# Two stages of graph attention and graph convolution: a PSUM turn freed in two pieces, an earlier table load with more marking matmuls, and a last graph finished row by row

**Profiler page.** How to read it: one execution, slowest core, us unless ns; L and a number is a source line. 1 busy time by engine, 2 the same in 40 slices (tenths; PEclk the granted TensorE clock), 3 DMA queues, 4 the chain that set the end, 5 groups by cost and what they waited for, 6 DMA issues and landing times.

```text
span 2016.8 us, 36197 instructions
## 1 busy us (share of the span) xinstructions
PE 1992.4 (99%) x12996; PEld 1973.2 (98%) x12996; DVE 1529.2 (76%) x4398; ACT 1082.1 (54%) x2373; POOL 203.7 (10%) x425
## 2 busy tenths in 40 slices
PE   8999999999999999999999999999999999999997
PEld 8999999999999999999999999999999999999997
DVE  7777777777777767777677776777867777677777
ACT  6554655546555464555645555455464644646455
POOL 0101010110101101010010100101001010010110
PEclk9999999999999999999999999999999999999999
DMA  6110110101101001010100101001010010101100
GB/s 220 48 56 17 33 40 17 56 17 33 40 17 56 25 24 40 17 55 25 39 26 16 56 25 48 18 17 56 23 48 25 25 48 17 48 24 33 40 1 16
DMA packets 62255, 74.68 MB, mean 37 GB/s; under 512 B 3840, under 2 KB 61824, under 8 KB 61952
## 3 DMA queue, kind: packets, MB, share of 16 engines
q1 hardware_dynamic: 62080, 72.37, 11.3%
HBM read 59.77 MB, written 12.58 MB: 36 GB/s over the span
## 4 chain that ended last, share of the span: by engine, by line
PE 96%; DVE 2%; ACT 1%; issue 0%; DMA 0%; POOL 0%; DVEq 0%; ACTq 0%; POOLq 0%
PE gemm_ps L508 48%; PE ctx_ps L644 17%; PE gemm_ps L557 13%; PE turn_ps L508 7%; PE gemm_ps L562 7%; PE turn_ps L626 3%; PE turn_ps L613 1%; DVE hT L867 1%; ACT hT L749 1%; DVE small L958 0%; DVE arena L1020 0%; DVE arena L995 0%; DVE arena L1009 0%; DMA x_in<-xT_dram 0%; DVE small L962 0%
## 5 line engine op out<-in xcount | busy, mean ns | idle before, releaser
L508 PE MATMUL gemm_ps<-w_hi,hT 128*128 128x384 f32 x3072 | 843.1, 339 | 0.0
L508 PEld LDWEIGHTS gemm_ps<-w_hi,hT 128*128 128x128 f32 x3072 | 561.9, 188 | 1.0
L508 PE MATMUL gemm_ps<-w_lo,hT 128*128 128x384 f32 x1536 | 519.2, 338 | 0.0
L1148 POOL TENSOR_TENSOR small<-small,exps 128x2 f32<-128x2 f32 x192 | 142.2, 740 | 1750.9 <-DVE small L1076 714.4
L644 PE MATMUL ctx_ps<-val,probsT 128*128 128x386 f32 x1344 | 311.0, 339 | 0.0
L508 PEld LDWEIGHTS gemm_ps<-w_lo,hT 128*128 128x128 f32 x1536 | 288.9, 188 | 0.0
L731 ACT CAST proj<-gemm_ps 128x512 fp32r<-128x512 f32 x192 | 112.6, 587 | 326.8 <-PE gemm_ps L562 326.6
L557 PE MATMUL gemm_ps<-hT,w_hi 128*128 128x256 f32 x1152 | 283.5, 283 | 4.3 <-DVE w_lo L849 4.3
L557 PE MATMUL gemm_ps<-hT,w_lo 128*128 128x256 f32 x1152 | 283.2, 282 | 0.0
L726 ACT COPY gemm_ps<-bias_rows 128x384 f32<-128x384 f32 x512 | 240.5, 487 | 23.1 <-DVE val L855 18.9
L644 PEld LDWEIGHTS ctx_ps<-val,probsT 128*128 128x128 f32 x1344 | 239.3, 189 | 1.7
(11 more groups left out here) (95 smaller groups left out, 2685.5 us busy)
## 6 DMA issues: line engine op xcount, KB each, us to landing
x_in<-x_dram SPq DMA_DIRECT2D x32, 384.0 KB, 3.1
out_dram<-arena SPq DMA_DIRECT2D x32, 384.0 KB, 2.4
arena<-xT_dram SPq DMA_DIRECT2D x30, 384.0 KB, 3.2
adj<-adj_dram SPq DMA_DIRECT2D x32, 256.0 KB, 2.7
adjT<-adjT_dram SPq DMA_DIRECT2D x32, 256.0 KB, 3.0
sym<-side_dram SPq DMA_DIRECT2D x32, 256.0 KB, 3.7
x_mid<-w_dram SPq DMA_DIRECT2D x28, 192.0 KB, 2.8
arena<-w_dram SPq DMA_DIRECT2D x8, 192.0 KB, 4.6
```

Source lines behind the costliest of these rows:

```text
L508: ins = nc.tensor.matmul(out, st, mv, start=(fresh and done == 0), stop=(done == len(first + last) - 1), skip_group_check=not fresh)
L1148: gp.tensor_tensor(dst, src, exponent, ALU.pow).then_inc(pow_done, 1)
```

**Starting point.**

| | us |
|---|---|
| median of 3 executions (2018.47 to 2019.08) | 2018.86 |
| the profiled execution | 2018.51 |
| its span | 2016.8 |
| TensorE matmuls busy | 1992.4 (99%) |
| VectorE busy | 1529.2 (76%) |
| ScalarE busy | 1082.1 (54%) |
| GpSimd busy | 203.7 (10%) |

**Computes.**

```python
def _L0_gnn_ref(h, adj, W_left, W_right, W_lin, b_lin, ln_a, ln_b):     # layers 0 and 1
    for l in range(2):
        u_left = einsum('bih,bjh->bij', h, h @ W_left[l].T) / temper
        u_right = einsum('bih,bjh->bij', h, h @ W_right[l].T) / temper
        u = u_left * adj_tri + u_left * diag_mask + u_right * swapaxes(adj_tri, 1, 2)
        delta = exp(u) * adj
        attention = delta / (sum(delta, axis=2, keepdims=True) + 1e-10)
        h = relu(_layer_norm(attention @ (h @ W_lin[l].T + b_lin[l]), ln_a[l], ln_b[l]))
    return h

def _L1_gnn_ref(h, adj, Wl, bl, Ws, bs, Wr, br, ln_w, ln_b):            # layers 2 and 3
    for l in range(2):
        a = softmax(einsum('bid,bjd->bij', h, h) / temper)
        attn = a * adj / (sum(a * adj, axis=-1, keepdims=True) + 1e-10)
        ctx = (attn * upper) @ (h @ Wl[l].T + bl[l]) + diagonal(attn)[..., None] * (h @ Ws[l].T + bs[l]) \
            + (attn * lower) @ (h @ Wr[l].T + br[l])
        h = relu((ctx - mean(ctx)) / sqrt(var(ctx) + 1e-12) * ln_w[l] + ln_b[l])
    return h

x = _layernorm(x + _L0_gnn_ref(x, adj, ...), axis=-1)
x = _layernorm(x + _L1_gnn_ref(x, adj, ...), axis=-1)
```

**Patch.**

- Layer 1's turn: ScalarE copies columns 0 to 511 and 512 to 767 in two instructions, VectorE subtracts in two, and a new semaphore says that the first bank is free. The scores of layer 2 wait for that semaphore; they wait for the second high piece before their last chunk of features, and for the second low piece as before.
- The start: ScalarE's wait for the marking matmuls moves from the head of its list to its first seed, and there are 12 marking matmuls in place of 4.
- The last graph's layer 3: merge, norm, residual and statistics are done for row 0 and row 1 as separate items, the final scaling is one VectorE instruction per row in place of two on ScalarE, and each row has a store of its own.

```diff
 PROGRAM LAST, "dve" (end of the list)
-        probs/3/1 stats/3/0 merge/3/1 norm/3/1 resid/3/1 stats/3/1
+        probs/3/1 stats/3/0 merge/3/1/1 merge/3/1/2 norm/3/1/1 resid/3/1/1 stats/3/1/1 norm/3/1/2 resid/3/1/2
+        stats/3/1/2 finish/3/1/1 finish/3/1/2
 "act": finish/3/1 is taken out;  "pool":
-        merge/3/1 stats/3/1
+        merge/3/1/1 merge/3/1/2 stats/3/1/1 stats/3/1/2
+def rows_of(part):
+    return ((0, 1), (0,), (1,))[part]
...
+            def store_rows(s, i):
+                for r in range(ROWS):
+                    sp.wait_ge(y_ready[s], i + 1 + r)
+                    sp.dma_start(out_d[i, s, r], z[s][:, r, :]).then_inc(y_stored[s], 16)
...
-            for s in per:
-                store(s, PAIRS - 1)
+            store(0, PAIRS - 1)
+            store_rows(1, PAIRS - 1)
... featured_hi
                 elif k == 0:
-                    pe.wait_ge(turn_hi, TURN_HI_AT[i, (TURN, l - 1, s, 0)] + 1)
+                    pe.wait_ge(turn_hi, 2 * TURN_HI_AT[i, (TURN, l - 1, s, 0)] + 1)
+                elif k == KC - 1:
+                    pe.wait_ge(turn_hi, 2 * TURN_HI_AT[i, (TURN, l - 1, s, 0)] + 2)
... score_convolution
-                if TURN_AT[i, item]:
+                last_turn = TURNED[TURN_AT[i, item] - 1]
+                if plain(last_turn[1][1]):
+                    pe.wait_ge(first_bank_free, TURN_HI_AT[last_turn] + 1)
+                    if TURN_AT[i, item] > 1:
+                        pe.wait_ge(turn_free, TURN_AT[i, item] - 1)
+                else:
                     pe.wait_ge(turn_free, TURN_AT[i, item])
... marking matmuls
-            for b in range(GEMM_BANKS):
+            for b in range(3 * GEMM_BANKS):
-                last = nc.tensor.matmul(gemm_ps[b][:, :], zeros[:, 0:P], zeros[:, 0:BANK], start=True, stop=True)
+                last = nc.tensor.matmul(gemm_ps[b % GEMM_BANKS][:, :], zeros[:, 0:P], zeros[:, 0:BANK], start=True,
+                                        stop=True)
... ScalarE: seed, turn, head of the list
+                if SEED_AT[i, (item[0],) + item[1:]] == 0:
+                    act.wait_ge(bits_set, 2)
...
-                    nc.scalar.copy(hi, turn_ps[:, 0:KC * S]).then_inc(turn_hi, 1)
+                    for at in (slice(0, BANK), slice(BANK, KC * S)):
+                        nc.scalar.copy(hi[:, at], turn_ps[:, at]).then_inc(turn_hi, 1)
...
-            act.wait_ge(bits_set, 2)
             for i, item in PROGRAM["act"]:
... VectorE: turn, finish
-                    dve.wait_ge(turn_hi, TURN_HI_AT[i, item] + 1)
-                    vec.tensor_tensor(lo, turn_ps[:, 0:KC * S], hi, ALU.subtract).then_inc(turn_free, 1)
+                    for n, (at, free) in enumerate(((slice(0, BANK), first_bank_free), (slice(BANK, KC * S), turn_free))):
+                        dve.wait_ge(turn_hi, 2 * TURN_HI_AT[i, item] + n + 1)
+                        vec.tensor_tensor(lo[:, at], turn_ps[:, at], hi[:, at], ALU.subtract).then_inc(free, 1)
...
+                if l == 3:
+                    dve.wait_ge(pow_done, POW_AT[i, (STATS, l, s, part)] + 1)
+                    settle()
+                    for r in rows_of(part):
+                        vec.tensor_scalar(z[s][:, r, :], z[s][:, r, :], mean(s, r), col(s, ROOT + r, 1),
+                                          ALU.subtract, ALU.mult).then_inc(y_ready[s], 1)
+                    return
... merge, centre, scale_shift, relu_residual, mean_var, outer_stats: `for r in range(ROWS)` becomes
    `for r in rows_of(part)`, and the small columns are cut to the rows of the part; GpSimd's power likewise
```

More of the change, by code:

```diff
@@ L186 @@
         seed_value_self/3/1/1 seed_value_left/3/1/1 attend/3/1 seed_value_self/3/1/0 probs/3/1 value_left/3/1/0
-        value_left/3/1/1 value_self/3/1/1 value_self/3/1/0 finish/3/0 finish/3/1
+        value_left/3/1/1 value_self/3/1/1 value_self/3/1/0 finish/3/0
     """,
@@ L270 @@
 TURN_HI_AT = ordinals("act", (TURN,), lambda item: item[1] == 1)
+TURNED = list(TURN_AT)
 PROBS_AT = ordinals("act", (PROBS,))
@@ L274 @@
 VAR_AT = ordinals("dve", (CONTEXT, MERGE, STATS), lambda item: item[0] != CONTEXT or item[1] < 2)
-NB_AT = ordinals("pool", (MERGE, STATS), lambda item: item[0] == STATS or item[1] == 2)
+NB_AT = ordinals("pool", (MERGE, STATS), lambda item: item[3] == 0 and (item[0] == STATS or item[1] == 2))
 def build(nc, x_d, xT_d, adj_d, adjT_d, side_d, w_d, bias_d, lncol_d, lnrow_d, out_d):
@@ L388, in build @@
         turn_free = sem("turn_free")
+        first_bank_free = sem("first_bank_free")
         ctx_filled = sem("ctx_filled")
@@ L483, in _ @@
                     store(s, i - 1)
-            for s in per:
-                store(s, PAIRS - 1)
-            for s in per:
-                sp.wait_ge(y_stored[s], 16 * PAIRS)
+            store(0, PAIRS - 1)
+            store_rows(1, PAIRS - 1)
+            sp.wait_ge(y_stored[0], 16 * PAIRS)
+            sp.wait_ge(y_stored[1], 16 * (PAIRS + 1))
         @block.tensor
@@ L674, in _ @@
             pe.wait_ge(bits_set, 1)
-            for b in range(GEMM_BANKS):
-                zeros = hT[1][:, 0, :, :].rearrange("p k r -> p (k r)")
-                last = nc.tensor.matmul(gemm_ps[b][:, :], zeros[:, 0:P], zeros[:, 0:BANK], start=True, stop=True)
+            zeros = hT[1][:, 0, :, :].rearrange("p k r -> p (k r)")
+            for b in range(3 * GEMM_BANKS):
+                last = nc.tensor.matmul(gemm_ps[b % GEMM_BANKS][:, :], zeros[:, 0:P], zeros[:, 0:BANK], start=True,
+                                        stop=True)
             last.then_inc(bits_set, 1)
@@ L952, in mask_probs, with mean_var @@
                 step(vec.scalar_tensor_tensor(col(s, QSUM), col(s, Z), 1e-10, col(s, PDIAG), ALU.mult, ALU.add))
-            def mean_var(s, src, ready=dve_step, filled=None):
-                for r in range(ROWS):
+            def mean_var(s, src, ready=dve_step, filled=None, rows=range(ROWS)):
+                for r in rows:
                     if filled is not None:
@@ L968, in outer_stats @@
             def outer_stats(i, item):
-                _, l, s, _ = item
+                _, l, s, part = item
+                rows = rows_of(part)
                 if l == 1:
@@ L973, in outer_stats @@
                 settle()
-                mean_var(s, lambda r: z[s][:, r, :])
+                mean_var(s, lambda r: z[s][:, r, :], rows=rows)
                 settle()
-                step(vec.tensor_scalar(col(s, NMEAN), means(s), -1.0, None, ALU.mult))
-                vec.tensor_scalar(col(s, VARP), variances(s), 1e-5, None, ALU.add).then_inc(var_ready, 1)
+                if part == 0:
+                    step(vec.tensor_scalar(col(s, NMEAN), means(s), -1.0, None, ALU.mult))
+                vec.tensor_scalar(col(s, VARP + rows[0], len(rows)), variances(s)[:, rows[0]:rows[-1] + 1], 1e-5, None,
+                                  ALU.add).then_inc(var_ready, 1)
             def finish(i, item):
-                _, l, s, _ = item
+                _, l, s, part = item
+                if l == 3:
[5 more added lines that the diff above has]
+                    return
                 dve.wait_ge(pow_done, POW_AT[i, (STATS, l, s, 0)] + 1)
@@ L984, in finish, with context_read, centre @@
                                   ALU.subtract, ALU.mult).then_inc(z_ready[s][0], 1)
-            def context_read(i, item):
-                for r in range(ROWS):
+            def context_read(i, item, rows=range(ROWS)):
+                for r in rows:
                     dve.wait_ge(ctx_free[r], i * 6 + nth(item) - 1)
-            def centre(i, item, src):
+            def centre(i, item, src, rows=range(ROWS)):
                 _, l, s, _ = item
-                for r in range(ROWS):
+                for r in rows:
                     ins = vec.scalar_tensor_tensor(z[s][:, r, :], src(r), mean(s, r), ln_rows[:, l // 2, 0, :],
@@ L1007, in scale_shift @@
                 settle()
-                for r in range(ROWS):
+                for r in rows_of(item[3]):
                     step(vec.scalar_tensor_tensor(z[s][:, r, :], z[s][:, r, :], col(s, RS + r, 1), ln_rows[:, l // 2, 1, :],
@@ L1017, in relu_residual @@
                     dve.wait_ge(x_loaded[s], 16 * (i + 1))
-                for r in range(ROWS):
-                    dve.wait_ge(dve_step, done[0] - (ROWS - 1))
+                rows = rows_of(item[3])
+                for r in rows:
+                    dve.wait_ge(dve_step, done[0] - (len(rows) - 1))
                     ins = vec.scalar_tensor_tensor(z[s][:, r, :], z[s][:, r, :], 0.0, resid[:, r, :],
@@ L1059, in merge @@
             def merge(i, item):
-                _, l, s, _ = item
-                for r in range(ROWS):
+                _, l, s, part = item
+                rows = rows_of(part)
+                few = slice(rows[0], rows[-1] + 1)
+                for r in rows:
                     released(dve, i, (SELF, l, s, r))
@@ L1067, in merge @@
```

(21 more changed lines are left out.)

**Forecast.** TensorE was taken to bound the kernel, busy for 1992.4 of 2016.8 us. The terms 5.2 + 1.8 + 1.4 = 8.4 us gave 2010.5 us; the forecast was 2010.6 us, range 2008.0 to 2014.5.

**Outcome.** The kernel needs nearly the same time, 0.38% less.

| | us |
|---|---|
| changed kernel, median of 6 (2009.96 to 2011.53) | 2011.15 |
| kernel before beside it, median of 6 (2018.26 to 2019.08) | 2018.59 |
| ratio, 95% interval | 0.9962 (0.9949 to 0.9975) |
| span of the profiled execution, before and after | 2016.8 and 2009.4 |

The changed kernel is 7.4 us faster. The first two parts of its page: busy us, share of the span and instructions of each engine.

The account below looks back on a forecast made before the run.

Parts of the forecast that it names:

- The turn: Layer 2's score matmuls no longer wait for VectorE's subtraction in layer 1's turn: 14 x 0.37 = 5.2 us saved.
- The start: Before the first project: early table load (1.28 us) leaves the chain, extra marking matmuls may help; 1.8 us saved in all.
- The end: After the last matmul, 12.8 us remain: work by rows, scaling off ScalarE and a half-size last store save 1.4 us.
- 0.37 us per wait: Layer 2's first score matmul after layer 1's turn: could start near 195.60, starts at 195.97; idle time shows only 0.21.
- That the second piece costs nothing: Layer 1's turn: the second piece ends near 195.9, when the three leading matmuls per row are about done.
- the 0.15 us per engine: Layer 1's turn in pieces: an extra 0.15 us on each of ScalarE and VectorE, claimed to be hidden.
- the warm matmuls: Behind the first project: matmuls at 0.21 us instead of 0.118 cost about 1.2 us, which extra marking may give back.
- The price of the small instructions: Last graph's vector work by rows: more small instructions are the price of filling VectorE's wait; no size given.
- The slower side: Layer 1's turn: second subtraction late in every pair, new wait about 0.4 us; about 2020 us; chance of over 0.2% slower 0.03.

**Why the prediction was right, and where its terms were off.**

The kernel took 2011.15 us where 2010.6 had been forecast (2008.0 to 2014.5). **The main cause is the turn of layer 1**: with it alone changed, the kernel before took 2011.92 us against 2018.51 us, 6.6 us less, and with the turn put back alone the changed kernel took 2017.46 us.

That the total came out within 0.6 us was partly luck, since errors in the terms cancelled. The turn brought 1.4 us more than its term of 5.2. The start brought about 0.9 us less than its 1.8 and the end 0.7 us less than its 1.4. A further 0.8 us, for which there was no term, was lost again between 40 us and the last matmul; its cause is open.

**The turn, forecast 5.2 us, measured 6.6.** The mechanism was as forecast: the scores of layer 2 waited for VectorE's whole subtraction, and a bank released earlier removes all 14 waits. The first bank was free 1.31 us after ScalarE's start, where 1.32 had been worked out. The reading of 0.37 us per wait instead of the 0.21 shown as idle was right for the first matmul (0.36 us). The term was too small because the second matmul behind a wait was left out. It also starts 0.10 us late: 14 x 0.46 = 6.5 us. The reason is argued and not tested: the weight loads, which without the wait run 0.12 us ahead of their matmuls, restart together with them. That the second piece costs nothing was right too. Not foreseen was that part of the gain needs no earlier release. With two pieces but the scores still held until the second subtraction, start and end changed as well, the kernel took 2015.12 us, 3.4 us less than before, of which start and end bring about 1. VectorE starts on the first piece while ScalarE copies the second, and copy and subtraction together end after 1.64 us instead of 1.79: 14 x 0.15 = 2.1 us. The earlier release brings the other 4.0 us (2015.12 to 2011.15). The pieces also cost less than the 0.15 us per engine that had been forecast: the two ScalarE instructions together take 0.86 us, where one took 0.80, and the two VectorE instructions 1.02 us instead of 0.96. The Trainium skill, "ScalarE: Activation LUTs", section "What ACT_TABLE_LOAD costs", says that ACTIVATEs issued back to back overlap by about 93 ns. The trace is close to it: the two copies, 0.59 us for 512 columns and 0.38 us for 256, overlap by 0.11 us.

**The start, forecast 1.8 us, measured about 1 in the traces.** The whole times alone don't separate it from nothing: start and end together brought 1.0 us (ratio 0.9996, 0.9986 to 1.0005). The early table load did leave the chain: it runs at 0.80 us instead of 4.38, and the first project, the first product with weights, starts at 7.07 us instead of 8.18. The load takes 1.28 us in the trace. The Trainium skill, "ScalarE: Activation LUTs", section "What ACT_TABLE_LOAD costs", gives about 1283 ns for it, which the trace confirms. The step that failed is the warm matmuls: the extra marking matmuls on zeros were to give back some of the 1.2 us that the half clock costs behind the first project. The matmuls do get faster, 0.12 us apart instead of 0.21, and TensorE is 2.9 us ahead at the first value product. It then waits 0.9 us for a bias seed in ScalarE's list, behind copies that wait for transfers, and shortly after for VectorE's low part, and is 0.95 us ahead after 40 us. With 4 marking matmuls in place of 12 it was 1.2 us ahead there and the kernel took 2011.32 us, so the marks are worth nothing that can be measured. In the changed kernel's trace the twelve even delay the first project by about 0.3 us: it starts right behind the last of them, at 7.07 us, though its inputs were ready in time for 6.76. With the seed moved ahead of the blocked copy the kernel took 2010.64 us, within the spread; a late weight chunk in its trace leaves open what the seed's place costs. An unchanged start differed by 0.6 us after 40 us between two executions, so a finer figure isn't to be had from single traces.

**The end, forecast 1.4 us, measured 0.7.** The price of the small instructions had been named and not sized. The work on the first row does fill VectorE's wait for the last matmuls (0.38 us), as forecast. But merge, norm and statistics by row lengthen VectorE's part after the last matmul from 7.86 to 8.75 us: its busy time there grows from 7.0 to 7.8 us, because instructions that overlapped in pairs run one by one (two BATCH_NORM_STATS2 in a row took 1.01 us, apart they take 0.55 each) and small ones double in number. The idle time stays at 0.8 to 0.9 us, since gaps inside the chain of one row take the place of the wait. The scaling on VectorE and the half stores win 1.6 us. With only those by row and the vector work whole, the end took 12.0 us instead of 12.4 in the trace, and the kernel 2010.97 us, which the whole times don't tell from 2011.15. The Trainium skill, "DMA: Bandwidth & Descriptors", section "Anatomy of one DMA — SWDGE (gpsimd) path", describes a transfer's time as a fixed part of about 2.0 us, mostly the receipt of the write, plus bytes at a rate. No run here shows that path, as the stores here go through a hardware queue. Halving them from 384 to 192 KB takes the landing from 2.4 to 1.8 us; an estimate from these two is a fixed part of 1.2 us and 0.6 us for each 192 KB.

The slower side that had been named, a second piece that ends late, doesn't occur: the pieces end earlier than the whole.

**What to carry to other kernels.**

A PSUM tile that is copied by one engine and subtracted by a second can be worth cutting at the bank border when TensorE waits for it and needs only the first bank next. Here the cut paid twice: the overlap of the two engines won about 2 us, and the earlier release 4. When a waiting TensorE restarts, count its loss from the starts of the matmuls and include the second one; the idle time in the profile showed less than half of it, and none of it where the restart was 0.22 us late. And time won at a start that lives off transfers can be given back at the next waits, as 2.9 us became 0.95 here, so follow it past the loading of the weights before it is counted. Work on a last tile is not always faster by rows: here its small dependent instructions cost 0.9 us more.

**What was not expected of the hardware.**

- Of 0.46 us lost per wait only 0.21 show as idle time of the matmuls; the weight loads show 0.53. With the pieces and the late release 0.32 us are lost per wait, and the matmuls show none, the weight loads 0.38.
- The mean granted clock of the first stretches of 2 us each is shown as 1.00 throughout, yet 256-column matmuls start 0.21 us apart (1.2 GHz) until 13.6 us before the change and until 11.6 us with an early table and 4 marks. With 12 marking matmuls, which follow each other without a pause from 1.78 us on, they are 0.12 to 0.13 us apart (2.4 GHz) at 7.3 us, and again from 9.2 us on, after some that wait for weight splits.
- Landings in the first 10 us scatter: TensorE waited 1.6 us for the second weight chunk in one execution, and not at all in the changed kernel's.
